# A graph-attention layer on one core: the node stage worked in 50 groups inside the edge steps, with a burst of transposes after each scan

**Profiler page.** How to read it: one execution, slowest core, us unless ns; L and a number is a source line. 1 busy time by engine, 2 the same in 40 slices (tenths; PEclk the granted TensorE clock), 3 DMA queues, 4 the chain that set the end, 5 groups by cost and what they waited for, 6 DMA issues and landing times. The chain is left out here.

```text
span 2437.8 us, 39554 instructions
## 1 busy us (share of the span) xinstructions
PE 1655.1 (68%) x10601; PEld 1506.3 (62%) x10601; DVE 1277.8 (52%) x3604; ACT 511.4 (21%) x947; POOL 1662.9 (68%) x1761
## 2 busy tenths in 40 slices
PE   1386666667676667676766676666767575867998
PEld 0276666657676656565766566665666565756775
DVE  5755454544545545555454545454545555445664
ACT  2321111111111111111111111111111111114564
POOL 3577777777777777777777777777777777742221
PEclk9966766765766767676667676667667676665555
DMA  5412222221222212121222222222222221211111
GB/s 153 124 35 42 43 41 41 41 40 39 43 41 40 43 39 43 39 43 39 43 41 40 41 43 41 41 40 41 41 41 42 40 43 39 42 21 29 45 48 38
DMA packets 313075, 110.25 MB, mean 45 GB/s; under 512 B 265082, under 2 KB 284662, under 8 KB 313042
## 3 DMA queue, kind: packets, MB, share of 16 engines
q1 hardware_dynamic: 251492, 49.86, 10.6%
q0 software_dynamic: 53248, 54.63, 10.0%
q10 hardware_dynamic: 8302, 5.36, 0.8%
HBM read 96.70 MB, written 13.01 MB: 45 GB/s over the span
## 5 line engine op out<-in xcount | busy, mean ns | idle before, releaser
L829 POOL DMA_INDIRECT z<-table,idx x1664 | 1574.0, 946 | 512.2 <-issue 505.3
L565 PE MATMUL bank<-uwin,zT 97*128 (+1 forms) x3328 | 491.1, 309 | 0.8
L565 PEld LDWEIGHTS bank<-uwin,zT 97*128 97x128 f32 x3328 | 469.8, 225 | 11.7 <-issue 4.1
L547 PE MATMUL bank<-ident,z 128*97 128x128 f32 x1664 | 323.4, 357 | 204.4 <-DMA z<-table,idx 204.2
L701 DVE TENSOR_TENSOR prod<-bank,pick 128x512 f32<-128x512 f32 x208 | 143.8, 691 | 592.0 <-PE bank L565 578.5
L576 PEld LDWEIGHTS bank<-wmat,z 128*97 128x97 f32 x3328 | 432.1, 221 | 2.3 <-DVE wmat L682 2.2
L576 PE MATMUL bank<-wmat,z 128*97 128x64 f32 x3328 | 429.3, 300 | 1.8 <-DVE wmat L682 1.8
L547 PEld LDWEIGHTS bank<-ident,z 128*97 128x97 f32 x1664 | 283.7, 228 | 223.0 <-DMA z<-table,idx 223.0
L633 ACT ACTIVATE zT<-bank 97x512 f32<-97x512 f32 x416 | 238.5, 596 | 314.5 <-PE bank L547 310.1
L691 DVE TENSOR_TENSOR acc<-acc,bank 97x64 f32 x832 | 182.3, 219 | 90.0 <-DVE acc L691 6.7
L630 ACT ACTIVATE uwin<-bank 97x256 f32<-97x256 f32 x208 | 79.7, 383 | 673.4 <-PE bank L533 672.0
(11 more groups left out here) (156 smaller groups left out, 1305.6 us busy)
## 6 DMA issues: line engine op xcount, KB each, us to landing
z<-table,idx POOLq DMA_INDIRECT x1664
z<-in_edge_attr SPq DMA_DIRECT2D x207, 128.0 KB
acc<-in_x SPq DMA_DIRECT2D x4, 700.0 KB
h_rows<-acc SPq DMA_DIRECT2D x4, 700.0 KB
table<-acc SPq DMA_DIRECT2D x4, 700.0 KB
z<-h_rows SPq DMA_DIRECT2D x25, 112.0 KB
z<-in_x SPq DMA_DIRECT2D x25, 112.0 KB
out<-wmat SPq DMA_DIRECT2D x25, 112.0 KB
```

Of the source, the lines that this page charges most:

```text
L547: last = nc.tensor.transpose(zt_ps[bank][0:Z, i * T:(i + 1) * T], z[:, k, :], ident[:, :])
L565: last = nc.tensor.matmul(sc_ps[b % SB][:, t * H * W:(t + 1) * H * W], zT[:, b % 2, t * T:(t + 1) * T], cut[w], start=True, stop=True)
L829: pool.indirect_dma_start(z[:, par * K + k, 0:C], None, table, bass.IndirectOffsetOnAxis(ap=idx[:, par, k:k + 1], axis=0))\
```

**Starting point.**

| what | value |
|---|---|
| time, median of 3 runs | 2437.41 us (2436.77 to 2438.8) |
| the profiled execution's own time | 2439.57 us |
| its span | 2437.8 us |
| busy: PE, DVE, ScalarE (ACT), GpSimd (POOL) | 68%, 52%, 21%, 68% |
| mean granted clock of PE | 0.68 of full speed |
| 1000 to 1500 us (edge steps): PE busy, granted clock | 339.64 us, 0.69 |
| 2200 to 2320 us (almost all node stage): PE busy, granted clock | 102.01 us, 0.50 |

**Reference program.**

```python
h = relu(layernorm(x))                       # [12500, 64]
hn = layernorm(h, ln1_g, ln1_b)
q, k, v = hn @ Wq + bq, hn @ Wk + bk, hn @ Wv + bv   # two heads of 64
e = edge_attr @ We                           # [212500, 2 x 64]
alpha = sum(q[dst] * (k[src] + e), -1) / 8
ex = exp(alpha - segment_max(alpha, dst)[dst])
a = ex / (segment_sum(ex, dst)[dst] + 1e-8)
agg = segment_sum(a * (v[src] + e), dst)
# the node stage begins here
o = agg @ Wp + bp + h
y = gelu(layernorm(o, ln2_g, ln2_b) @ W1 + b1) @ W2 + b2 + o
return x + y
```

**Modification.** The node stage after the edge phase is taken out. Its work is cut into 50 groups of 250 nodes (GT x NP), and group c-4 is worked inside edge step c, on PE, DVE and ACT; the last two groups are worked at the end. GpSimd has no node work any more. The node groups take PSUM bank 6, so that the sums of the edges keep one bank (`AB = 1`) where they had two. After the last transpose of each scan PE makes 20 transposes of the identity into a bank that is not read before it is written again (`pe_spin`). A comparison on the chip, made before the edge phase, tells whether each group's nodes are all summed in time; where they aren't, another path works the groups after the edges.

```diff
+GT = 2
+GN = GT * NP
+NGRP = N // GN
+LAG = 4
+SPIN = 20
...
+        def act_pack(act, g):
+            if later(g):
+                act.wait_ge(pr_ready, g)
+            nc.scalar.activation(st[:, :, :], acc[0:Z, :, bass.ds(g * GN, GN)], ACT.Copy).then_inc(st_ready, 1)
+
+        def pe_project(pe, g):
+            pe.wait_ge(st_ready, g + 1)
...
+            for h in range(H):
+                for t in range(GT):
+                    last = nc.tensor.matmul(pr_ps[:, h, t, :], st[:, h, t::GT], vmat[:, h, :], start=True, stop=True)
+            last.then_inc(pr_ready, 1)
+
+        def pe_turn(pe, g):
+            wait_apart(pe, norm_ready, g + 1)
+            for t in range(GT):
+                last = nc.tensor.transpose(oT_bank[:, t * NP:(t + 1) * NP], on[:, t, :], ident[0:NP, 0:NP])
+            last.then_inc(oT_ps, 1)
...
+        def act_deviation(act, g):
+            act.wait_ge(var_ready, g + 1)
+            nc.scalar.activation(sd, mv[:, :, 1], ACT.Sqrt, bias=eps_col[0:NP, :]).then_inc(sd_ready, 1)
...
+        def act_hidden(act, g):
+            nc.scalar.preload_act_table(ACT.Gelu)
+            act.wait_ge(hid_ps, g + 1)
+            nc.scalar.activation(hT[0:C, :], hid_bank, ACT.Gelu, bias=b1c[:, :]).then_inc(hid_sb, 1)
+
+        def dve_centre(dve, g):
...
+            dve.wait_ge(pr_ready, g + 1)
+            link(nc.vector.tensor_scalar(den, pr_ps[:, :, :, C], 1e-8, None, ALU.add))
+            dve.wait_ge(g_in, g * 32 + 32)
+            link(nc.vector.tensor_tensor(hb[:, :, :], hb[:, :, :], rows[0:NP, :].unsqueeze(1).broadcast_to([NP, GT, C]), ALU.add))
+            joined(1)
+            link(nc.vector.reciprocal(den_r, den))
+            joined()
+            for h in range(H):
+                for t in range(GT):
+                    if h:
+                        joined(1)
+                    link(nc.vector.scalar_tensor_tensor(oo[:, t, :], pr_ps[:, h, t, 0:C], den_r[:, h, t:t + 1],
+                                                        oo[:, t, :] if h else hb[:, t, :], ALU.mult, ALU.add))
+            for t in range(GT):
+                joined(1)
+                link(nc.vector.bn_stats(stats[:, t, :], oo[:, t, :]))
+            wait_apart(dve, dve_c, g * LINKS + (n[0] - 1))
+            link(nc.vector.bn_aggr(mv[:, 0, :], stats[:, 0, :]))
+            wait_apart(dve, dve_c, g * LINKS + (n[0] - 1))
+            nc.vector.bn_aggr(mv[:, 1, :], stats[:, 1, :]).then_inc(var_ready, 1)
+            nc.vector.tensor_tensor(ob, oo, xb[:, :, :], ALU.add).then_inc(ob_ready, 1)
+
+        def dve_normalise(dve, g):
+            dve.wait_ge(sd_ready, g + 1)
+            nc.vector.reciprocal(rstd, sd).then_inc(dve_c, 1)
+            dve.wait_ge(dve_c, g * LINKS + LINKS)
+            for t in range(GT):
+                last = nc.vector.tensor_scalar(on[:, t, :], oo[:, t, :], mv[:, t, 0:1], rstd[:, t:t + 1], ALU.subtract, ALU.mult)
+            last.then_inc(norm_ready, 1)
...
+            AB = 1 if streamed else 2
...
             def pe_sums(pe, c, par, b):
                 pe.wait_ge(wmat_ready, c * NB + (b + 1))
-                if not (isinstance(c, int) and c == 0 and b < 2):
-                    pe.wait_ge(acc_added, c * (NB * PB) + (b - 1) * PB)
+                if not (isinstance(c, int) and c == 0 and b < AB):
+                    pe.wait_ge(acc_added, c * (NB * PB) + (b - AB + 1) * PB)
...
+            def pe_spin(n):
+                for _ in range(n):
+                    nc.tensor.transpose(uw_ps[:, 0:P], ident[:, :], ident[:, :])
...
-            def pe_scan(pe, c):
+            def pe_scan(pe, c, g=None):
...
+                if g is not None:
+                    pe_first(pe, g)
                 wait_apart(pe, top_ready, c + 1)
...
+                if g is not None:
+                    pe_second(pe, g)
                 wait_apart(pe, ends_top, c * H + H)
...
                 nc.tensor.transpose(sn_ps[:, 2 * T + R:2 * T + 2 * R], top2[:, :], ident[0:R, 0:R]).then_inc(logwT, 1)
+                if streamed:
+                    pe_spin(SPIN)
...
             def pe_step(pe, c, par, half, sums=True, g=None):
                 wait_apart(pe, meta_in[par], half * 64 + 64)
                 v = windows(ENG.PE, keys[:, par, :], 0, 1 if span else PB)
+                if g is not None:
+                    pe_project(pe, g)
                 for b in range(NB):
                     pe_scores(pe, c, par, half, b, v)
+                    if g is not None and b == 2:
+                        pe_turn(pe, g)
                     if sums:
                         pe_sums(pe, c - 1, 1 - par, b)
...
                     dve_scores(dve, own, c, par, half, b)
                     if sums:
                         dve_add(dve, c - 1, b, v)
+                    if g is not None and b == 0:
+                        dve_centre(dve, g)
+                    if g is not None and b == 1:
+                        dve_normalise(dve, g)
                 dve_scan(dve, own, c, par)
+                if g is not None:
+                    dve_finish(dve, g)
```

More of the change, by code:

```diff
@@ L142, in gnn_kernel @@
         w1 = sb("w1", [C, C])
-        w2 = sb("w2", [C, C])
+        w2 = sb("w2", [C + 1, C])
         b1c = sb("b1c", [C, 1])
-        rows = sb("rows", [P, 2, C])
+        rows = sb("rows", [P, C])
         idx = sb("idx", [P, 2, K], I32)
@@ L167, in gnn_kernel @@
         spare = sb("spare", [1, 1])
+        pad_i = top_ends[:, :, :].rearrange("a h k -> a (h k)").bitcast(I32)
+        flag_row = fwd2[:, :, :].rearrange("a h k -> a (h k)")
         gone = sb("gone", [1, H])
@@ L171, in gnn_kernel @@
         wexp = sb("wexp", [P, H, K])
+        hb = sb("hb", [NP, GT, C])
+        xb = sb("xb", [NP, GT, C])
+        st = sb("st", [Z, H, GN])
+        oT = sb("oT", [C, GN])
+        hT = sb("hT", [C + 1, GN])
         banks = [ctx.enter_context(nc.psum_tensor(f"bank{i}", [P, 512], F32)) for i in range(8)]
@@ L261, in scalar_1 @@
             act.dma_start(w1[:, :], W1).then_inc(weights_in, 16)
-            act.dma_start(w2[:, :], W2).then_inc(weights_in, 16)
-            for i, b in enumerate((bp, b2)):
-                act.dma_start(rows[:, i, :], b.rearrange("(a n) -> a n", a=1).broadcast_to([P, C])).then_inc(weights_in, 16)
+            act.dma_start(w2[0:C, :], W2).then_inc(weights_in, 16)
+            act.dma_start(w2[C:C + 1, :], b2.rearrange("(a n) -> a n", a=1)).then_inc(weights_in, 16)
+            act.dma_start(rows[:, :], bp.rearrange("(a n) -> a n", a=1).broadcast_to([P, C])).then_inc(weights_in, 16)
             act.wait_ge(edges_in, 96)
@@ L426, in vector_1 @@
                 segment(s, p)
+            dve.wait_ge(ids_c, 8)
+            NC = NGRP - 1
+            first = rel_t[0:1, (LAG - 1) * K:(LAG - 1 + NC - 1) * K + 1:K]
+            ahead = flag_row[0:1, 64:64 + NC]
+            link(nc.vector.tensor_scalar(ahead, iota[0:1, 0:NC], float(GN), float(GN), ALU.mult, ALU.add))
+            link(nc.vector.tensor_tensor(ahead, first, ahead, ALU.is_ge))
+            link(nc.vector.tensor_reduce(flag_row[0:1, 2:3], ahead, X_AXIS, ALU.min))
             dve.wait_ge(ids_t, 4)
@@ L475, in gnn_kernel @@
         scan_done = sem("scan_done")
-        passed = {nc.tensor: sem("pe_passed"), nc.gpsimd: sem("pool_passed")}
+        iota_ok = sem("iota_ok")
+        passed = {ENG.PE: sem("pe_passed"), ENG.Pool: sem("pool_passed"), ENG.DVE: sem("dve_passed")}
         def wait_apart(eng, signal, value):
             eng.wait_ge(signal, value)
-            eng.sem_inc(passed[eng if eng in passed else (nc.tensor if eng.engine == ENG.PE else nc.gpsimd)], 1)
+            eng.sem_inc(passed[eng.engine], 1)
         def slot(par, g):
@@ L500, in over_chunks, with block_of @@
                 body(last - 1, (last - 1) % 2, (last - 1) // 2)
+        GS = GT * C
+        part = stat[0:NP, :, :].rearrange("p a t -> p (a t)")
+        def block_of(first):
+            return part[:, first:first + GS].rearrange("p (t c) -> p t c", c=C)
+        oo, on, ob, fin = (block_of(i * GS) for i in range(4))
+        den = part[:, 4 * GS:4 * GS + 4].rearrange("p (h t) -> p h t", h=H)
+        den_r = part[:, 4 * GS + 4:4 * GS + 8].rearrange("p (h t) -> p h t", h=H)
+        stats = part[:, 4 * GS + 8:4 * GS + 20].rearrange("p (t s) -> p t s", t=GT)
@@ new lines, in gnn_kernel @@
+        mv = part[:, 4 * GS + 20:4 * GS + 24].rearrange("p (t s) -> p t s", t=GT)
+        sd = part[:, 4 * GS + 24:4 * GS + 26]
+        rstd = part[:, 4 * GS + 26:4 * GS + 28]
+        pr_ps = banks[6][0:NP, 0:H * GT * (C + 1)].rearrange("p (h t c) -> p h t c", h=H, c=C + 1)
+        oT_bank = banks[6][0:C, 512 - GN:512]
+        hid_bank = banks[6][0:C, 0:GN]
+        y_bank = banks[6][0:NP, GN:GN + GS]
+        g_in = sem("g_in")
+        st_ready = sem("st_ready")
+        out_done = sem("out_done")
@@ new lines, in gnn_kernel, with later @@
+        pr_ready, var_ready, sd_ready, norm_ready, ob_ready = (sem("pr_ready"), sem("var_ready"), sem("sd_ready"),
```

(175 more changed lines are left out.)

193 lines of the change are left out of this document (12 added, 181 removed).

**Outcome.** Run time went up by 7.6%.

The changed kernel takes 2622.01 us (2619.43 to 2624.25 in four runs) against 2437.23 us before (here the median of four runs): 1.0757 times the time, with an interval of 1.0738 to 1.0775. It is 7.6% slower. The profiled execution took 2624.25 us, its span is 2622.2 us.

What follows compares the result with a forecast made beforehand. The prediction took the chain of PE and DVE, no longer the gathers, as the bound: about 7.5 us onto 35.5, steps of 42 to 43 us; 2235 + 48 x 2.6 is about 2360 us, range 2238 to 2540.

Steps and rivals of the forecast that it cites:

- What was to be won: After the last edge sums: 228 us of the span follow; without the node stage two groups remain, an estimated 25 us.
- break-even: In the 48 steps that hold a group: each may grow by 4.2 us before the gain is gone.
- The bound moves from the gathers to the chain of PE and DVE: In the edge steps: gathers set at least 40 us before; afterwards PE and DVE work sets 42 to 43 us.
- The length of a step: Edge steps with a node group: about 7.5 us added onto 35.5, giving 42 to 43 us.
- a chain of 35.5 us: PE and DVE work in an edge step before the change, without PE's wait for gathered rows: about 35.5 us.
- DVE's centring: On DVE between two batches: some 11 short operations of 0.2 to 0.3 us, about 3 us that PE waits for.
- the single bank, turning and normalising: In each step with a group: normalising, the turning transposes and one sums bank add some 1.5 us more.
- the projection: On PE, in each step with a node group: takes about 1 us.
- the burst: PE's 20 transposes after the scan: cost 2.6 us at full clock, 5 at half; give back perhaps 1.5 us.
- The way to the other side that was named: PE idles some 4 us during DVE's node work, last two batches at half clock: 47 us steps, 2570 us; slower 0.34.

**Why the prediction was wrong.**

The kernel became slower because PE works most of each edge step at the half clock, after two short waits that the change brought: one for the single PSUM bank of the edge sums, one for the normalised node rows. The loss of clock can weigh more than the waits. In an early step that holds no node group, the single bank alone made 44.1 us out of 32.9: the same work of PE took 34.2 us in place of 23.95, and the waits for the bank were 1.9 us. With transposes of the identity put ahead of the waits, so that PE kept the full clock for longer (mean clock 0.84 against 0.61) and every wait remained in the code, the kernel took 2366.3 us in place of 2622.0: 256 us. With a second PSUM bank for the edge sums and the turning of the node rows moved from the third batch to the fourth, it took 2282.8 us: 339 us.

- **What was to be won: right.** The forecast said that 228 us of the span came after the last edge sums, that two groups would remain at the end for some 25 us, and that a step could grow by 4.2 us before the gain was gone. After the change the last sums are added at 2607.0 us and 15 us follow. The gain on that side was there, a little larger than forecast. Against it stood 51 steps that became longer, by 7.6 us on average, where the forecast counted the 48 with a group: the three without one that make sums already took 44.1 to 44.4 us, as much as the 44.2 us at which the forecast put the break-even.
- **The bound moves from the gathers to the chain of PE and DVE: right.** GpSimd, which waited 0.3 us for PE in 500 us of the edge steps before, waited 84.8 us for it there after.
- **The length of a step: wrong, and this is the step that failed.** The forecast was 42 to 43 us; it is 47.4, against 40.0 before. The forecast took a chain of 35.5 us from before and added DVE's centring (3 us), the single bank, turning and normalising (1.5 us), the projection (1 us) and the burst (2.6 to 5 us, less 1.5 us won back because the first batch then runs at the full clock). The added work was not underpriced: PE's two waits and the turning came to 2.9 us (1.35, 1.0 and 0.6) for those 4.5, the projection took 1.2 and the burst 4.5. What failed is that the chain itself was left at its length of before, and the single bank was priced as a wait alone. The scores, sums, transposes and windows that both kernels have took 3.5 us a step more of PE, where the sum had 1.5 us less; 35.5, 2.9, 1.2, 4.5 and 3.5 make 47.6 us. Within a step of the changed kernel the sums went from 1.58 to 2.76 us and the scores from 1.99 to 3.62 when the granted clock fell from 1.00 to 0.50. The kernel whose waits were filled came to 42.3 us a step and 2366.3 us, close to the 2360 us that were forecast, but in part by luck: it makes 38 more transposes in a step, which the forecast did not have.
- **The way to the other side that was named: right in kind.** The forecast gave idle PE, half clock in the last two batches and the single bank, with steps of 47 us and about 2570 us. That is what happened, but the chance on a slower kernel was one in three. It named the wrong wait to begin with: as a rule PE did not stand idle for 4 us while DVE centres and normalises. The fall came after the 1.35 us for the single bank, a wait that the forecast had put at a part of 1.5 us and had not tied to the clock.
- **The burst: wrong in sign.** The forecast had it as a net cost of 1 to 3.5 us a step. Without it the kernel took 2710.8 us, 89 us more, and a step 49.4 us. In some steps without it the clock never left 0.50. What was measured is the burst in the changed kernel, with its waits; what it is worth without them no run here shows.
- **Neither wait is the whole cause.** With the second bank alone the kernel took 2445.6 us, with the turning moved alone 2470.1 us. How much of the 339 us is the waiting time and how much the clock was taken apart only in one step without a node group, where work at the lower clock was 10.2 us and the waits for the bank 1.9; the kernel with all waits in the code and the higher clock says that the clock by itself can be worth 256 us, the filling transposes already paid for.

The Trainium skill's page "TensorE: Matmul & The Clock Gate", under "A second HAM failure mode: psum-queue depth-cycling", tells of a kernel in which PE idles briefly between groups as it goes around its PSUM banks, so that its clock swings. This trace agrees in 44 of the 48 steps with a group: 1.35 us before the sums, then 0.50 after 1.00. The Trainium skill's page "PSUM — Partial Sum Buffer", under "PSUM bank collisions raise a hardware error", says that a matmul that writes a region of PSUM while VectorE copies out of it raises an error. In this kernel the next batch's sums would also overwrite values that DVE has not added yet, so with one bank PE is made to wait for DVE's whole add. The trace shows that order, the add's end at 1215.38 us and the sums at 1215.43 us; a collision itself no run here shows.

**What to carry to other kernels.**

When work is moved into the slack of a step, price the work at both clock levels, the work that was there before included, and ask of each new wait on PE what clock it leaves behind; in this kernel the removal of two waits of little over 1 us a step gave 339 us, more than the 228 us of the stage that was moved. A PSUM bank given up to make room turns the reader's time into a wait on PE, and a result that DVE makes late should be asked for a batch later; both moves together turned 7.6% slower into 6.4% faster than before. Whether a low clock is the cause can be tested without a redesign: put useless transposes ahead of the waits and see whether the kernel gets faster.

**What the runs showed of the hardware that was not expected.**

After a wait of 1.35 us on PE the clock fell from 1.00 to 0.50 within 1.5 to 2.6 us in 44 of 48 steps. The length of the wait does not settle it: in the other four steps the clock held for some 8 us after the same wait, and in the kernel whose waits were filled it held for about 13 us after a wait of 1.30 us for the node rows, in nearly all the steps that have one.

A busy PE in the profile does not say that the clock will rise either. In the changed kernel PE worked almost without a pause from 1224.57 to 1240.1 us on sums, scores and transposes, and the clock stayed at 0.50 all that time; in the steps read it was back at 1.00 within the 4.53 us of the burst after the scan or just after. In the kernel without the burst a whole step of 50 us passed at 0.50, with PE busy for 2.19 to 2.50 us of each 2.5 us from 1210 to 1217.5 us. Why these stretches did not raise the clock and others did, no run here settles.
